# Attention with queries and keys padded to all 64 rows of a tile, and value products in four parts over two turns

## The chip, the cores and the metric

The kernel runs on the 8 cores of one Trainium2 chip, as one launch. Each core computes the whole of the first three layers for one of the two sequences (four cores hold the same one) and in the last layer its own 128 rows. The time is that of the slowest core in microseconds (us); less is better.

## The reference

The input `x` is (2, 512, 512) in float32. Four layers follow each other; each is a layer norm, an attention-like branch, a feed-forward branch, and `x + branch * silu(feed-forward)`. Two of them bear on this change. Layer 0 has 32 heads of 16 features with one key and value head for all:

```
q = (x @ wq).reshape(B, T, 32, 16);  k = x @ wk;  v = x @ wv
scores = einsum('bqhd,bkd->bhqk', q, k) / sqrt(16), causal
probs = softmax(scores)
out = einsum('bhqk,bkd->bqhd', probs, v).reshape(B, T, C) @ wo
```

Layer 2 has the same form with keys, values and biases for each head; the kernel runs both through one function. Layer 1 is a retention with 32 heads of 128 features, layer 3 a small attention over a core's own rows.

## The kernel before, in words

`attention` is called twice, for layer 0 (names `l0_`, `shared_kv=True`) and for layer 2 (`l2_`, `shared_kv=False`, `biased=True`). All products are made nearly exact by splitting each float32 operand in a high and a low part. For the scores the parts are stacked on the contraction: a head's 16 features stand three times, as high, low, high of the queries against high, high, low of the keys, which is 48 rows (`R3`). Two heads are a pair: one lies in partitions 0 to 47, the other in 64 to 111, and their matmuls run beside each other on the two halves of the array. Row 48 of each half (`MROW`) holds -1 with the keys and, once it is known, the row maximum with the queries, so that the product gives score minus maximum over 49 rows.

The 32 heads are 4 groups of 4 pairs. For each group a projection makes queries (and in layer 2 keys) for 8 heads, `store_queries` and `store_keys` write them to DRAM (`q_d`, `k_d`) in three DMAs of 256 KB each, and `load_pair(m)` reads pair m back into one of five slots of `qp` (and `kp`), one DMA for each head.

The loop is over turns n = -3 to 16. In turn n TensorE (PE) does the following, in this order; L numbers are lines of the kernel before:
- `cols(n, 0..2)` (L579): scores of pair n with the keys on partitions, from which ScalarE (ACT) takes the exponentials `exponentials(n, 0..2)` (L675) into `probs`;
- `rows(n+3, 0..2)` (L553, the mask products at L557): scores of pair n+3 with the queries on partitions, from which VectorE (DVE) takes the maxima (L758);
- `turn_maxima(n+2)` (L565): a transpose of the maxima of pair n+2, which DVE keeps (L765) and SyncE (SP) sends by DMA into row 48 of the pair's queries (L425). Right behind that, SP issues `load_pair(n+4)` (L417, L421);
- `values(quad, part)` (L596): two pairs are a quad; its four heads' value products run beside each other on four column strips of 32, in one bank, `PV_BANK`. They are done wholly in the even turn n = 2 quad + 2: 512 columns behind `rows(n+3, 1)` and 768 columns at the turn's end. They wait for GpSimd (POOL), whose `select` (L490) sets the upper triangle of `probs` to zero, and for ACT's copy of the quad before out of the bank (`parts`, L705).
- the projections of the next group in certain turns.

In turn 2 quad + 3 ACT copies the quad out and SP stores it (L468). When two quads are stored, SP reads their numerators and denominators back (L463, L464, turns 6, 10 and 14), and in turns 7, 11 and 15 ACT takes the logarithm and exponential of the denominators (L719, L721) and POOL multiplies and splits (`norm`, L498 to L502). Both stand ahead of that turn's `exponentials(n, 2)` on ACT and of `select(n)` on POOL. All engines work strictly in their own order. The waits are semaphore counts.

Of the kernel before, what the change touches and what calls it, by code (L numbers as in the profile page):

```python
# [282 lines left out]
def attention(core, name, first, oh, ol, last_heads, shared_kv, biased, load_ahead):  # L283
# [19 lines left out]
    R3 = 3 * E  # L303
    MROW = R3
# [13 lines left out]
    with Stage(core, name) as st:  # L318
# [16 lines left out]
        q_d = nc.dram_tensor(name + "_q", [G, U, 3, E, T], F32).ap()  # L335
# [23 lines left out]
        else:  # L359
# [4 lines left out]
            k_d = nc.dram_tensor(name + "_k", [G, U, 3, E, T], F32).ap()  # L364
# [21 lines left out]

        def values_at(n):

            return (n - 2) // 2 if n % 2 == 0 and n >= 2 else None

        def parts_at(n):

            return (n - 3) // 2 if n % 2 == 1 and n >= 3 else None

        @block.sync
        def _(sp):
# [13 lines left out]

            def load_pair(m):
                g, p = divmod(m, PG)
                if m >= QS:
                    sp.wait_ge(cols_scored, 3 * (m - QS) + 3)
                sp.wait_ge(q_stored[g], 48)
                for h in range(2):
                    sp.dma_start(f32(qp[64 * h:64 * h + R3, m % QS, :]), q_d[g, 2 * p + h]).then_inc(q_in[m % QS], 16)  # L417
                if not shared_kv:
                    sp.wait_ge(k_stored[g], 48)
                    for h in range(2):  # L420
                        sp.dma_start(f32(kp[64 * h:64 * h + R3, m % QS, :]), k_d[g, 2 * p + h]).then_inc(k_in[m % QS], 16)  # L421

# [10 lines left out]
            if not shared_kv:  # L433
                sp.wait_ge(k_ready, 1)
# [7 lines left out]
            for n in range(-LEAD, NP + 1):  # L442
# [34 lines left out]
        def _(pool):  # L477
# [26 lines left out]
            if not shared_kv:  # L504
                pool.memset(f32(kp[:, :, :]), -1.0).then_inc(k_ready, 1)
# [3 lines left out]
            for n in range(-LEAD, NP + 1):  # L509
                if split_at(n):  # L510
                    low_piece(*split_at(n))
                if n % 4 == 3 and n >= 7:
                    norm((n - 7) // 4)
                if 0 <= n < NP:
                    select(n)

        @block.tensor
        def _(pe):
# [18 lines left out]
            def rows(m, r):  # L537

                n = m - LEAD
                if r == 0:  # L540
                    pe.wait_ge(q_in[m % QS], 32 * (m // QS + 1))
                    if shared_kv:
                        pe.wait_ge(k_ready, 1)
                    else:
                        pe.wait_ge(k_in[m % QS], 32 * (m // QS + 1))
# [22 lines left out]
            def cols(m, r):  # L568
# [8 lines left out]
                for j, (k, off, size) in enumerate(rounds[r]):  # L577
                    for h in range(2):
                        last = pe.matmul(ps[:, b + h, off - rounds[r][0][1]:off - rounds[r][0][1] + size],  # L579
                                         kp[64 * h:64 * h + R3 + 1, keys(m), k * P:(k + 1) * P],  # L580
                                         qp[64 * h:64 * h + R3 + 1, m % QS, T - size:T], start=(j == 0),
# [3 lines left out]
            def values(quad, part):  # L585

                if part == 0:
# [4 lines left out]
                for k, off, size in ([(0, 0, 512)], [(1, 512, 384), (3, 896, 128), (2, 1024, 256)])[part]:  # L592
                    for h in range(4):
                        head = 4 * quad + h
                        v = vaug[:, 0, k, 0, :] if shared_kv else vaug[:, head // U % VS, k, head % U, :]
                        last = pe.matmul(ps[32 * h:32 * h + 32, PV_BANK, T - size:T], v,  # L596
                                         probs[:, head // 2 % PS, h % 2, off:off + size], start=(k == 0), stop=(k == 2),
                                         skip_group_check=True)
                if part == 1:
# [17 lines left out]
            for n in range(-LEAD, NP + 1):  # L617
# [4 lines left out]
                if 0 <= n + 2 < NP:  # L622
                    turn_maxima(n + 2)
                if 0 <= n < NP:
# [3 lines left out]
                if values_at(n) is not None:  # L628
                    values(values_at(n), 0)
# [17 lines left out]
                if values_at(n) is not None:  # L647
                    values(values_at(n), 1)

        @block.scalar  # L650
        def _(act):
# [6 lines left out]
            def high(kind, g, bank):  # L658
# [3 lines left out]
                if g >= 1:  # L662
                    act.wait_ge(q_stored[g - 1] if kind == 0 else k_stored[g - 1], 48)
# [33 lines left out]
            for n in range(-LEAD, NP + 1):  # L697
# [14 lines left out]
                if split_at(n):  # L712
                    split_high(*split_at(n))
                if n % 4 == 3 and n >= 7:
# [7 lines left out]
                if 0 <= n < NP:  # L722
                    exponentials(n, 2)
# [5 lines left out]
        def _(dve):  # L729
            def low(kind, g, bank):  # L730
# [3 lines left out]
                if g >= 1:  # L734
                    dve.wait_ge(q_stored[g - 1] if kind == 0 else k_stored[g - 1], 48)
# [1570 lines left out]
def laid_out(inputs):  # L2306
# [59 lines left out]
    d["minus"] = np.where(np.arange(P) % 64 == 48, -1, 0).astype(f32).reshape(P, 1)  # L2366
    d["tri"] = (i <= j).astype(f32)
# [41 lines left out]
```

## Time and profile before

| | us |
|---|---|
| median of three runs (1148.28 to 1157.09) | 1150.1 |
| the profiled execution | 1151.84 |
| its span, from the first to the last instruction on its slowest core (core 6) | 1150.1 |
| PE busy in it | 964.0 (84%) |
| DVE, ACT, POOL busy | 604.1, 453.4, 438.4 |
| spans of the eight cores | 1130.8 to 1150.1 |
| mean granted TensorE clock of the eight cores | 0.842 to 0.862 |

A row of a timeline begins with the start and the duration in us, then engine, line, operation, the tiles (out <- in) and a count where rows were merged; `[x <- y]` is the idle time ahead of it and what ended that. PEld is TensorE's load of stationary operands, SPq the queue of SP, which only issues DMAs. The granted clock is a share of 2.4 GHz, so 0.50 is 1.2 GHz, and a mean between is time at each of the two.

### The profile page before, as it was taken

How to read it: one execution, taken by the hardware profiler on the slowest of the kernel's cores; microseconds unless marked ns; L12 is line 12 of the kernel's file. 1: busy time of each engine (PE TensorE's matmuls, PEld its weight loads, DVE VectorE, ACT ScalarE, POOL GpSimd, SP SyncE). 2: the span in 40 equal slices, each digit the busy share in tenths (PEclk: the TensorE clock that was granted, in tenths of full speed). 3: DMA queues.
4: the chain of work that ended last, by engine and by line, in shares of the span. 5: the costliest groups of instructions: out<-in, count | busy, mean ns of one | idle time of the engine just before them, and what ended most of it. 6: DMA issues, size and time to landing. Idle time of an engine off the chain costs nothing. (4 is left out here: it accounts for less than half of the span.)

```text
span 1150.1 us, 13619 instructions; the slowest of 8 cores (1130.8 to 1150.1 us)
## 1 busy us (share of the span) xinstructions
PE 964.0 (84%) x4608; PEld 706.1 (61%) x4608; DVE 604.1 (53%) x1012; ACT 453.4 (39%) x933; POOL 438.4 (38%) x438
## 2 busy tenths in 40 slices
PE   4888967999668999999999999969477988867777
PEld 3654435887546777777777777756365754635447
DVE  4444323666466857676867676753624234213642
ACT  2133352454335454545464546354312234232232
POOL 0021344774255555564646464530121123132410
PEclk8677577999779999999999999989677588567865
DMA  2334221320334322222232322300153344212000
GB/s 70 92 111 116 91 81 65 136 102 0 103 104 107 83 83 83 83 83 83 83 83 83 83 83 83 92 0 1 36 169 92 101 126 128 69 38 83 0 24 9
DMA packets 49156, 90.32 MB, mean 79 GB/s; under 512 B 8160, under 2 KB 9184, under 8 KB 48320
## 3 DMA queue, kind: packets, MB, share of 16 engines
q1 hardware_dynamic: 49088, 89.46, 26.5%
q8 instruction: 37, 0.61, 0.2%
q14 instruction: 31, 0.25, 0.1%
HBM read 75.35 MB, written 13.96 MB: 78 GB/s over the span
## 5 line engine op out<-in xcount | busy, mean ns | idle before, releaser
L1787 POOL TENSOR_TENSOR ret_wl<-mix_pieces,ret_wh 128x512 fp32r<-128x512 f32 x116 | 150.3, 1318 | 86.3 <-ACT ret_wh L1680 86.3
L758 DVE TENSOR_REDUCE l_mcol<-banks 128x2 f32<-128x1024 f32 (+3 forms) x128 | 101.4, 820 | 114.9 <-PE banks L557 114.5
L675 ACT ACTIVATE l_probs<-banks 128x1024 f32<-128x1024 f32 (+1 forms) x96 | 83.3, 883 | 154.0 <-PE banks L579 153.7
L1861 DVE SCALAR_TENSOR_TENSOR ret_dec<-ret_rows,mix_lw,ret_limit 128x128 f32<-128x128 f32 x128 | 102.5, 860 | 10.0 <-DMA ret_rows<-decay_rows 9.5
L490 POOL TENSOR_SCALAR_AFFINE_SELECT l_probs<-l_probs 128x256 f32<-128x256 f32 x128 | 47.4, 406 | 125.6 <-ACT l_probs L675 125.6
L93 PE MATMUL banks<-xnT_high,ret_wh 128*128 128x512 f32 x196 | 87.9, 449 | 7.3 <-DVE ret_wl L1277 3.9
L1680 ACT ACTIVATE ret_wh<-mix_pieces 128x512 fp32r<-128x512 f32 x116 | 68.5, 623 | 43.6 <-PE banks L95 19.5
L553 PE MATMUL banks<-l_kp,l_qp 48*128 48x512 f32 (+3 forms) x256 | 51.4, 443 | 39.8 <-DMA l_kp<-l_k 16.5
L596 PE MATMUL banks<-l_probs,l_vaug 128*32 128x256 f32 (+3 forms) x512 | 62.7, 630 | 21.5 <-POOL l_probs L490 21.4
L94 PE MATMUL banks<-xnT_low,ret_wh 128*128 128x512 f32 x196 | 80.1, 409 | 0.0
L95 PE MATMUL banks<-xnT_high,ret_wl 128*128 128x512 f32 x196 | 80.0, 408 | 0.0
L93 PE MATMUL banks<-ret_wh,ret_yh 128*128 128x512 f32 x128 | 54.0, 422 | 24.9 <-DVE ret_yl L1896 24.9
L1801 POOL TENSOR_TENSOR ret_qT<-ret_rope_a,ret_rope_b 128x512 f32<-128x512 f32 x32 | 42.7, 1335 | 68.4 <-DVE ret_rope_b L1877 52.9
L480 POOL TENSOR_TENSOR l_wl<-mix_w,l_wh 128x512 fp32r<-128x512 f32 x16 | 20.2, 1271 | 124.2 <-ACT l_wh L656 124.2
L93 PE MATMUL banks<-ret_wh,xnT_high 128*128 128x512 f32 x144 | 62.8, 436 | 0.0
L553 PEld LDWEIGHTS banks<-l_kp,l_qp 48*128 48x128 f32 x256 | 29.9, 252 | 50.0 <-DMA l_qp<-l_q 24.7
L579 PE MATMUL banks<-l_qp,l_kp 49*128 49x512 f32 (+3 forms) x256 | 54.6, 476 | 4.4 <-ACT l_probs L675 2.0
L94 PE MATMUL banks<-ret_wl,xnT_high 128*128 128x512 f32 x144 | 57.6, 400 | 0.0
L95 PE MATMUL banks<-ret_wh,xnT_low 128*128 128x512 f32 x144 | 57.6, 400 | 0.0
L93 PE MATMUL banks<-ffn_weh,xnT_high 128*128 128x512 f32 x128 | 51.2, 400 | 7.3 <-POOL ffn_wel L855 7.0
L1696 ACT ACTIVATE ret_half_gate<-banks 128x512 f32<-128x512 f32 x36 | 21.5, 597 | 89.5 <-PE banks L95 77.2
L557 PE MATMUL banks<-l_maskr,identr 128*128 128x128 f32 (+1 forms) x192 | 56.6, 386 | 0.0
(351 smaller groups left out, 2351.2 us busy)
## 6 DMA issues: line engine op xcount, KB each, us to landing
mix_pieces<-in_l_gw SPq DMA_DIRECT2D x36, 256.0 KB, 3.0
mix_pieces<-in_l_q SPq DMA_DIRECT2D x32, 256.0 KB, 2.7
mix_pieces<-in_l_wo SPq DMA_DIRECT2D x32, 256.0 KB, 2.8
ret_rows<-decay_rows SPq DMA_DIRECT2D x32, 256.0 KB, 4.1
l_qp<-l_q SPq DMA_DIRECT2D x64, 96.0 KB, 2.3
layer_we<-in_l_we SPq DMA_DIRECT2D x6, 1024.0 KB, 7.3
l_q<-l_qh SPq DMA_DIRECT2D x16, 256.0 KB
mix_w<-in_l_wqkv SPq DMA_DIRECT2D x4, 768.0 KB, 5.0
```

Of the source, the lines that this page charges most:

```text
L93: pe.matmul(out, lh, rh, start=(start and c == 0), stop=False)
L94: pe.matmul(out, lh, rl, start=False, stop=False)
L95: last = pe.matmul(out, ll, rh, start=False, stop=(stop and c == n - 1))
L553: pe.matmul(ps[:, b + h, off:off + size], qp[64 * h:64 * h + R3, m % QS, i * P:(i + 1) * P], kp[64 * h:64 * h + R3, keys(m), 0:size], star ...
L557: last = pe.matmul(ps[:, b + h, col:col + blocks * P].rearrange("p (b n) -> p b n", n=P), core.identr[:, :], maskr[:, :].unsqueeze(1).broa ...
L579: last = pe.matmul(ps[:, b + h, off - rounds[r][0][1]:off - rounds[r][0][1] + size], kp[64 * h:64 * h + R3 + 1, keys(m), k * P:(k + 1) * P ...
L596: last = pe.matmul(ps[32 * h:32 * h + 32, PV_BANK, T - size:T], v, probs[:, head // 2 % PS, h % 2, off:off + size], start=(k == 0), stop=( ...
L675: act.activation(probs[:, m % PS, :, off:off + widths[r]], ps[:, b:b + 2, 0:widths[r]], ACT.Exp, scale=SCALE).then_inc(exp_done, 1)
L758: last = dve.reduce_max(mcol[:, m % 2, :, i], ps[:, b:b + 2, off:off + size], AX.X)
L1680: act.activation(parts(p)[0], w[:, i % RING, :], ACT.Copy).then_inc(w_high, 1)
L1787: pool.tensor_tensor(low_part, w[:, i % RING, :], f32(high_part), ALU.subtract).then_inc(w_low, 1)
L1861: last = dve.scalar_tensor_tensor(out=dec[:, s % 2, h, :], in0=rows[:, s % ROWS, h, :], scalar=lw[:, t, c:c + 1], in1=limit[:, :], op0=ALU ...
```

## The change

It has these parts.
- **64 rows.** `q_d` and `k_d` have a fourth block of 16 rows for each head. `store_pads` fills it once per group by a DMA from an input of zeros (for the queries) or of -1 in its first row and zeros (for the keys). A pair is then 128 rows in a piece: `load_pair` is one DMA for `qp` and one for `kp`, and the matmuls at L553 and L579 contract over 64 rows. The `memset` of `kp` is gone.
- **Values in four parts.** `values(quad, j)` with j = 0, 1 in the even turn, 2, 3 in the odd one; each turn has one part ahead of `cols(n, 1)` and one behind `rows(n+3, 1)`. The order of blocks is now 512, 128, 384, 256 columns.
- **What follows them.** The copy out of the bank and its store move to the next even turn, 2 quad + 4; the reading back of numerators and denominators moves from turns 6, 10, 14 to 7, 11, 15.
- **Order on ACT and POOL.** `exponentials(n, 2)` and `select(n)` now stand ahead of the logarithm, exponential and `norm` of turns 7, 11, 15.

```diff
+            def store_pads(g):
+                sp.dma_start(q_d[g, :, 3], ins["pads"][0]).then_inc(q_stored[g], 16)
+                if not shared_kv:
+                    sp.dma_start(k_d[g, :, 3], ins["pads"][1]).then_inc(k_stored[g], 16)
...
-                sp.wait_ge(q_stored[g], 48)
-                for h in range(2):
-                    sp.dma_start(f32(qp[64 * h:64 * h + R3, m % QS, :]), q_d[g, 2 * p + h]).then_inc(q_in[m % QS], 16)
+                sp.wait_ge(q_stored[g], 64)
+                sp.dma_start(f32(qp[:, m % QS, :]), q_d[g, 2 * p:2 * p + 2]).then_inc(q_in[m % QS], 16)
...
+        pieces = [(0, 0, 512), (3, 896, 128), (1, 512, 384), (2, 1024, 256)]
         def values_at(n):
-            return (n - 2) // 2 if n % 2 == 0 and n >= 2 else None
+            if n < 2:
+                return []
+            quad = (n - 2) // 2
+            return [(quad, j) for j in (range(4) if quad == NQ - 1 else ((0, 1), (2, 3))[n % 2])]
         def parts_at(n):
-            return (n - 3) // 2 if n % 2 == 1 and n >= 3 else None
+            return (n - 4) // 2 if n % 2 == 0 and n >= 4 else None
...
                 if q_product_at(n):
+                    store_pads(q_product_at(n))
                     store_queries(q_product_at(n))
...
-                if n % 4 == 2 and n >= 6:
-                    g = (n - 6) // 4
+                if n % 4 == 3 and n >= 7:
+                    g = (n - 7) // 4
                     for slot in range(2):
                         sp.wait_ge(parts_stored[slot], 16 * (g + 1))
...
(in tensor)
-                        pe.matmul(ps[:, b + h, off:off + size], qp[64 * h:64 * h + R3, m % QS, i * P:(i + 1) * P],
-                                  kp[64 * h:64 * h + R3, keys(m), 0:size], start=(j == 0), stop=False)
+                        pe.matmul(ps[:, b + h, off:off + size], qp[64 * h:64 * h + HALF, m % QS, i * P:(i + 1) * P],
+                                  kp[64 * h:64 * h + HALF, keys(m), 0:size], start=(j == 0), stop=False)
...
                 if 0 <= n + 2 < NP:
                     turn_maxima(n + 2)
+                for quad, j in values_at(n)[0:1]:
+                    values(quad, j)
                 if 0 <= n < NP:
                     cols(n, 1)
                 if n + LEAD < NP:
                     rows(n + LEAD, 1)
-                if values_at(n) is not None:
-                    values(values_at(n), 0)
+                for quad, j in values_at(n)[1:]:
+                    values(quad, j)
...
-                if values_at(n) is not None:
-                    values(values_at(n), 1)
...
(in scalar; in gpsimd select(n) moves in the same way ahead of norm)
+                if 0 <= n < NP:
+                    exponentials(n, 2)
                 if n % 4 == 3 and n >= 7:
                     g = (n - 7) // 4
                     act.wait_ge(parts_in, 32 * (g + 1))
...
-                if 0 <= n < NP:
-                    exponentials(n, 2)
```

TensorE, before, in layer 0: from the transpose of the maxima in the first turn with values (turn 2) to the same place one turn on. L596 are the value products, `32x512` is 32 output partitions by 512 columns.

```order
L565 MATMUL banks<-ident,l_mcol 8x128
L579 MATMUL banks<-l_qp,l_kp 128x384 x2
L579 MATMUL banks<-l_qp,l_kp 128x128 x2
L553 MATMUL banks<-l_kp,l_qp 128x384 x2
L553 MATMUL banks<-l_kp,l_qp 128x128 x2
L557 MATMUL banks<-l_maskr,identr 128x256 x2
L596 MATMUL banks<-l_probs,l_vaug 32x512 x4
L579 MATMUL banks<-l_qp,l_kp 128x256 x2
L553 MATMUL banks<-l_kp,l_qp 128x256 x2
L557 MATMUL banks<-l_maskr,identr 128x128 x2
L596 MATMUL banks<-l_probs,l_vaug 32x384 x4
L596 MATMUL banks<-l_probs,l_vaug 32x128 x4
```

The same place of the change, where the value products are L602, the transpose L571, `cols` L585 and `rows` L559.

```order
L571 MATMUL banks<-ident,l_mcol 8x128
L602 MATMUL banks<-l_probs,l_vaug 32x512 x4
L585 MATMUL banks<-l_qp,l_kp 128x384 x2
L585 MATMUL banks<-l_qp,l_kp 128x128 x2
L559 MATMUL banks<-l_kp,l_qp 128x384 x2
L559 MATMUL banks<-l_kp,l_qp 128x128 x2
L563 MATMUL banks<-l_maskr,identr 128x256 x2
L602 MATMUL banks<-l_probs,l_vaug 32x128 x4
L585 MATMUL banks<-l_qp,l_kp 128x256 x2
L559 MATMUL banks<-l_kp,l_qp 128x256 x2
L563 MATMUL banks<-l_maskr,identr 128x128 x2
```

The first part moved ahead of `cols(n, 1)`, and two of the four parts have left this turn for the next.

SP's queue, before, in layer 0 from turn 5 (query store of group 3) to turn 7. L399 to L402 store the queries, L468 a quad's parts, L463 and L464 read them back, L2245 is the load of weights of the next stage.

```order
L399 DMA l_q<-l_qh 8x16x512 [waits l0_q_high]
L400 DMA l_q<-l_qh 8x16x512
L402 DMA l_q<-l_ql 8x16x512 [waits l0_q_low]
L468 DMA l_parts<-layer_parts 128x512 [waits load_loaded]
L2245 DMA layer_we<-in_l_we 128x512
L425 DMA l_qp<-l_mrow 2x4x128 [waits l0_max_kept]
L417 DMA l_qp<-l_q 48x512 [waits l0_q_stored2,l0_cols_scored]
L417 DMA l_qp<-l_q 48x512
L463 DMA layer_numerators<-l_parts 128x1x512 [waits l0_parts_stored1,l0_parts_stored0]
L464 DMA layer_denominators<-l_parts 128x1x512
```

The same stretch of the change, one turn longer (L417 is now the store of the pads, L426 the pair load, L433 the maxima, L476 the parts, L471 and L472 the reading back).

```order
L417 DMA l_q<-in_pads 8x8192
L403 DMA l_q<-l_qh 8x16x512 [waits l0_q_high]
L404 DMA l_q<-l_qh 8x16x512
L406 DMA l_q<-l_ql 8x16x512 [waits l0_q_low]
L2251 DMA layer_we<-in_l_we 128x512
L433 DMA l_qp<-l_mrow 2x4x128 [waits l0_max_kept]
L426 DMA l_qp<-l_q 128x512 [waits l0_q_stored2,l0_cols_scored]
L476 DMA l_parts<-layer_parts 128x512 [waits load_loaded]
...
L426 DMA l_qp<-l_q 128x512 [waits l0_q_stored2,l0_cols_scored]
L471 DMA layer_numerators<-l_parts 128x1x512 [waits l0_parts_stored1,l0_parts_stored0]
L472 DMA layer_denominators<-l_parts 128x1x512
```

The parts went from ahead of the pair's load to behind it, and the reading back from turn 6 to behind the pair's load of turn 7.

## Rows read from the trace of the kernel before

**Rows 1.** Windows of both attention loops, core 6: us, busy by engine, PEclk, DMA, GB/s

```profile
53.00:166.00 113.00, 96.74 (x572) 54.09 (x572) 45.96 (x70) 45.86 (x59) 29.66 (x67) 0.69 0.34 99
872.00:1028.00 156.00, 132.09 (x746) 85.71 (x744) 49.70 (x75) 50.57 (x67) 35.82 (x72) 0.68 0.33 95
```

**Rows 2.** Timeline of PE in layer 0, turns 10 to 12

```profile
135.43 1.94 PE L596 MATMUL banks<-l_probs,l_vaug 128*32 128x512 f32 x8
137.29 0.58 PE L579 MATMUL banks<-l_qp,l_kp 49*128 49x256 f32 x2
...
138.63 2.79 PE L596 MATMUL banks<-l_probs,l_vaug 128*32 128x384 f32 x24
141.35 0.79 PE L579 MATMUL banks<-l_qp,l_kp 49*128 49x512 f32 x2
...
143.33 0.79 PE L579 MATMUL banks<-l_qp,l_kp 49*128 49x384 f32 x4
...
146.86 0.79 PE L579 MATMUL banks<-l_qp,l_kp 49*128 49x512 f32 x2
```

**Rows 3.** The same view in layer 2, turn 4, at the full clock

```profile
924.52 1.06 PE L596 MATMUL banks<-l_probs,l_vaug 128*32 128x512 f32 x8
925.51 0.39 PE L579 MATMUL banks<-l_qp,l_kp 49*128 49x256 f32 x2
```

**Rows 4.** Windows of single stretches, columns as in rows 1

```profile
126.00:130.00 4.00, 3.62 (x23) 2.10 (x22) 2.80 (x5) 2.99 (x4) 0.43 (x2) 0.93 0.00 1
130.00:154.00 24.00, 22.40 (x107) 11.74 (x107) 9.97 (x15) 8.86 (x11) 7.12 (x14) 0.50 0.37 113
...
977.00:1001.00 24.00, 22.03 (x114) 16.22 (x114) 4.44 (x7) 3.49 (x5) 1.60 (x5) 0.51 0.20 61
```

**Rows 5.** Waits of layer 0's loop: who waited for whom, us, times, longest

```profile
PE banks L553 <- DMA l_qp<-l_q: 8.9, 5, 4.1
...
PE banks L553 <- ACT l_probs L675: 2.6, 2, 1.6
```

**Rows 6.** The same of layer 2's loop

```profile
PE banks L596 <- POOL l_probs L490: 11.1, 3, 7.8
...
PE banks L553 <- DMA l_kp<-l_k: 4.9, 2, 2.4
...
PE banks L553 <- DMA l_qp<-l_q: 4.2, 1, 4.2
...
PE banks L553 <- ACT l_probs L675: 3.2, 4, 1.3
```

**Rows 7.** Timeline of layer 0, turns 9 and 10, all engines

```profile
126.52 1.02 ACT L675 ACTIVATE l_probs<-banks 128x1024 f32<-128x1024 f32 x1 [3.67 <-PE banks L579]
...
127.44 0.59 ACT L705 ACTIVATE layer_parts<-banks 128x512 f32<-128x512 f32 x1
...
129.25 0.80 SPq L417 DMA_DIRECT2D l_qp<-l_q  x2
...
131.89 0.29 PEld L553 LDWEIGHTS banks<-l_kp,l_qp 48*128 48x128 f32 x2 [1.60 <-DMA l_qp<-l_q]
```

**Rows 8.** Timeline of SP in layer 0, turns 5 and 6

```profile
99.52 1.34 SPq L468 DMA_DIRECT2D l_parts<-layer_parts  x1
...
103.08 1.45 SPq L417 DMA_DIRECT2D l_qp<-l_q  x2
...
107.67 0.59 SPq L464 DMA_DIRECT2D layer_denominators<-l_parts  x1
```

**Rows 9.** Waits of SP itself in layer 0's loop, columns as in rows 5

```profile
SPq L399 <- ACT l_qh L668: 12.6, 3, 6.7
```

**Rows 10.** Timeline at the end of layer 0's attention

```profile
167.93 0.64 ACT L719 ACTIVATE l_inverse<-layer_denominators 128x512 f32<-128x512 f32 x1
...
172.54 1.48 POOL L490 TENSOR_SCALAR_AFFINE_SELECT l_probs<-l_probs 128x256 f32<-128x256 f32 x4
174.08 4.14 PE L596 MATMUL banks<-l_probs,l_vaug 128*32 128x512 f32 x32 [8.09 <-POOL l_probs L490]
```

More of the change, by code:

```diff
@@ L414, in load_pair @@
                     sp.wait_ge(cols_scored, 3 * (m - QS) + 3)
-                sp.wait_ge(q_stored[g], 48)
-                for h in range(2):
-                    sp.dma_start(f32(qp[64 * h:64 * h + R3, m % QS, :]), q_d[g, 2 * p + h]).then_inc(q_in[m % QS], 16)
+                sp.wait_ge(q_stored[g], 64)
+                sp.dma_start(f32(qp[:, m % QS, :]), q_d[g, 2 * p:2 * p + 2]).then_inc(q_in[m % QS], 16)
                 if not shared_kv:
-                    sp.wait_ge(k_stored[g], 48)
-                    for h in range(2):
-                        sp.dma_start(f32(kp[64 * h:64 * h + R3, m % QS, :]), k_d[g, 2 * p + h]).then_inc(k_in[m % QS], 16)
+                    sp.wait_ge(k_stored[g], 64)
+                    sp.dma_start(f32(kp[:, m % QS, :]), k_d[g, 2 * p:2 * p + 2]).then_inc(k_in[m % QS], 16)
             def load_maxima(m):
@@ L432, in _ @@
                 sp.dma_start(vb[:, :], ins[name + "_bv"].partition_broadcast(P)).then_inc(bias_in, 16)
-            if not shared_kv:
-                sp.wait_ge(k_ready, 1)
+            store_pads(0)
             sp.wait_ge(w_low, NW)
@@ L511, in _ @@
                     low_piece(*split_at(n))
+                if 0 <= n < NP:
+                    select(n)
                 if n % 4 == 3 and n >= 7:
                     norm((n - 7) // 4)
-                if 0 <= n < NP:
-                    select(n)
         @block.tensor
@@ L579, in cols, with values @@
                         last = pe.matmul(ps[:, b + h, off - rounds[r][0][1]:off - rounds[r][0][1] + size],
-                                         kp[64 * h:64 * h + R3 + 1, keys(m), k * P:(k + 1) * P],
-                                         qp[64 * h:64 * h + R3 + 1, m % QS, T - size:T], start=(j == 0),
+                                         kp[64 * h:64 * h + HALF, keys(m), k * P:(k + 1) * P],
+                                         qp[64 * h:64 * h + HALF, m % QS, T - size:T], start=(j == 0),
                                          stop=(j == len(rounds[r]) - 1))
                 last.then_inc(cols_scored, 1)
-            def values(quad, part):
-                if part == 0:
+            def values(quad, j):
+                if j == 0:
                     pe.wait_ge(selected, 2 * quad + 2)
@@ L591, in values @@
                         pe.wait_ge(parts_kept, quad)
[L592 to L599, printed above, removed]
+                k, off, size = pieces[j]
+                for h in range(4):
+                    head = 4 * quad + h
+                    v = vaug[:, 0, k, 0, :] if shared_kv else vaug[:, head // U % VS, k, head % U, :]
+                    last = pe.matmul(ps[32 * h:32 * h + 32, PV_BANK, T - size:T], v,
+                                     probs[:, head // 2 % PS, h % 2, off:off + size], start=(j == 0), stop=(j == 3),
+                                     skip_group_check=True)
+                if j == 3:
                     last.then_inc(pv_done, 1)
@@ L2366, in laid_out @@
     d["minus"] = np.where(np.arange(P) % 64 == 48, -1, 0).astype(f32).reshape(P, 1)
+    pads = np.zeros((2, 8, 16, T), f32)
+    pads[1, :, 0] = -1
+    d["pads"] = pads
     d["tri"] = (i <= j).astype(f32)
```

19 lines of the change are left out of this document (8 added, 11 removed).

## The prediction

> **What bounds the kernel now.** I read the windows of the two attention loops first. They take 113 and 156 us [rows 1], and TensorE is busy for 97 and 132 us of them; DVE, ACT and POOL stay under half. So the loops hang on TensorE and on the waits that it meets in its own order. The granted clock in them is 0.69 and 0.68. Since it has two levels, 1.2 and 2.4 GHz, a share of (1 - 0.69) / 0.5 = 62% of the first loop and 64% of the second is at 1.2 GHz: 70 + 100 = 170 us.
>
> Then the timeline of PE, to price one turn. At 1.2 GHz turn 11, which has no value products, goes from 141.35 to 146.86, 5.5 us with no wait [rows 2]. The value products of a quad take 137.29 - 135.43 = 1.86 us for 512 columns and 141.35 - 138.63 = 2.72 us for 768. At 2.4 GHz the 512 columns take 0.99 us [rows 3]. A pair of turns is thus 2 x 5.5 + 4.6 = 15.6 us at 1.2 GHz.
>
> Last the waits of PE. In layer 0 it waits 8.9 us for query loads, the longest 4.1, and 2.6 us for exponentials [rows 5]. In layer 2 it waits 4.9 us for keys in two waits, 4.2 us for queries in one, 3.2 us for exponentials and 11.1 us for POOL, of which 7.8 us are one wait at the loop's end [rows 6]. A wait not only costs itself. It also thins TensorE's work, and the clock falls: from 977 us, after 2.4 us of waiting for keys, 24 us are at 0.51 [rows 4, 6]. But a wait isn't needed. Turn 9, with no value products, runs from 126 to 130 at a mean of 0.93, with 3.6 of 4 us busy, and the 24 us from 130 on are at 0.50 [rows 4].
>
> **The change part by part.** The sum is made against the profiled span of 1150.1 us. That execution took 1151.84, 0.2% over the median of 1150.1, so I use the same difference for the median.
>
> *64 rows.* The matmuls keep their number and their columns. Those over 49 rows and 48 rows cost the same by column, and the time went with the columns in all rows above, so I count 0 for the added rows. A pair's load is one DMA in place of two. The two issues take SP 0.80 us [rows 7], so the load lands 0.4 us earlier in layer 0 and about 0.8 in layer 2, where the second of the key issues was last. That counts only where PE waits for it: four long waits, -2 us. Each load carries a third more bytes, 64 KB per operand, which I put at 0.2 to 0.4 us each at the rate of a busy queue: +1. The pads are 256 KB more per group (512 in layer 2). They are issued just ahead of SP's wait for ACT's queries, which is 12.6 us in three waits [rows 9], so they cost nothing; without that cover each would delay the stores by the 1.3 us that such a DMA took in a full queue [rows 8]. Net -1.
>
> *The parts' store behind the pair's load.* Before the wait of 4.1 us in turn 7, SP issued the parts' store at 99.52 for 1.34 us, and only at 103.08 the pair [rows 8]. The store now comes behind the pair. In layer 2 the wait of 4.2 us has the same order ahead of it. I take 2 us off each: -4, with bounds 0 and -8.
>
> *Values in the odd turns.* An odd turn at 2.4 GHz is too short for its next pair. In turn 9 the load was issued at 129.25, and PE loaded it at 131.89 after 1.6 us of waiting [rows 7]. With half of the value products, the odd turn is longer by 2.3 us at 1.2 GHz and 1.2 at 2.4. This covers the waits of 2.6 [rows 5], 4.9 and one 1.3 of the 3.2 us [rows 6]: -8.8, with bounds -4 and -10.
>
> *More entries into the value products.* A line through 512 columns in 1.86 us and 768 in 2.72 has 3.36 ns per column and 0.14 us left per entry [rows 2]. Two more entries per quad, 16 quads: +4.5 us. The Trainium skill speaks against this part: "Mode switching requires drain" (TensorEngine Tiling (Array Packing), Key Properties), so each change between 64-row tiles and 32-column tiles empties the array. [...]
>
> *A new wait for the bank.* The first part of a quad now starts about where `cols(n, 1)` did, 1.98 us into the turn at 1.2 GHz [rows 2]. It needs ACT's copy of the quad before, which is now in the same turn, behind `exponentials(n, 0)`. Exponential and copy take from 126.52 to 128.03, 1.5 us [rows 7], behind 0.8 us of `cols(n, 0)`: 2.3 us or a little more. PE waits 0.3 to 0.6 us, 14 times: +6, with bounds +3 and +9. Queued behind it are `cols(n, 1)`, the next exponentials and the next maxima.
>
> *A later reading back.* Numerators and denominators are now read in turn 7 and are needed by ACT at its end; `exponentials(n+1, 0)` and the copy stand behind them, and PE waits for the copy. In turn 9 the pair's issue began 2.7 us behind the first exponential's start [rows 7]. Two issues of 0.6 [rows 8] and 2.2 us of landing (129.65 to 131.89) put the denominators at 2.7 + 0.4 + 1.2 + 2.2 = 6.5 us; then log and exponential take 1.3 [rows 10], 7.8 in all. The next first exponential is due after about 4.9 us at 2.4 GHz and 7.9 at 1.2: late by 2.9 or by nothing. In turn 7 of layer 2 three key stores stand ahead in the queue; a load behind such stores came 4 us late [rows 6, 8], so 7. I take 7 + 3 x 1 = +10 us, with bounds 0 and +18.
>
> *Exponentials and select ahead of the norm.* PE waited for POOL in layer 2 another 11.1 - 7.8 = 3.3 us in two waits [rows 6]; I count one of them, half, as behind a norm: -1.7. At the loop's end it is more. The last exponentials waited for log and exponential (from 167.93), and the last select, at 172.54, for POOL's norm; PE started at 174.08 [rows 10]. Now the exponentials can start at 168.0 and end at 168.6, select ends at 170.1, and the copy of the quad before, behind log and exponential, at 168.6 + 1.3 + 0.6 = 170.5. PE starts at about 170.6: -3.5 us per layer, -7 with layer 2's 7.8 us wait, bounds -2 and -10. With -1.7: -8.7.
>
> Sum without the clock: -1 - 4 - 8.8 + 4.5 + 6 + 10 - 8.7 = **-2.0 us**, ends about -20 and +20.
>
> *The clock.* No row shows value products in every turn. The bound on one side is no change. The bound on the other is that all 170 us at 1.2 GHz go to 2.4: a turn then takes about 4.9 us (the pair's load chain) in place of 7.8, 0.38 less: -65 us. The nearest rows are the stretches from 130 and from 977 [rows 4], 48 us. The first began in a turn without value products, the second after a wait that the longer odd turn covers. If these hold 2.4 GHz, 48 x 0.38 = 18 us go; of the rest some will rise (after the shortened 4.1 us wait) and some will fall (after the new waits). I take **-14 us**. Together 1150.1 - 2.0 - 14 = 1134.
>
> **Rivals.** *A. The clock holds through most of both loops.* Each turn then has dense value products and full rows, and the mean goes from 0.69 to about 0.9. For it: the clock fell in the sparsest turn, with hardly a wait. Against: waits of some 2 to 4 us stay at the group starts. 54 us at 1.2 GHz would be left of 170: 116 x 0.38 = -44, so about 1104.
>
> *B. The clock doesn't answer to the new order.* The two stretches stay as they are; only the -2 is left: 1148. For it: a stretch at 0.50 went on through 22.4 busy of 24 us, value products among them [rows 4]. The Trainium skill has such a rule: it is idle gaps between bursts of matmuls that bring the clock down (TensorE: Matmul & The Clock Gate, "Why this matters for your kernels"). The stretch from 977 agrees with it, the one from 130 doesn't.
>
> *C. Slower: the reading back stalls each odd-to-even change.* With the denominators late by the 7 us of layer 2's turn 7 also in the other three, the wait costs 28 us in place of 10; it decides where the load lands more than 3 us behind the next first exponential's due time. Each wait then drops the clock like that of 4.2 us, for some 8 us each, 4 x 8 x 0.38 = 12. 1148 + 18 + 12 = 1178, or half of it, 1163, where only layer 2 is hit. For it: SP's queue is in program order and PE has nothing to do in that time. Against: with three of the four no stores stand ahead.
>
> **How the numbers follow.** Forecast 0.42 (1122 to 1146), A 0.24, B 0.20, C 0.14. About 1% (11.5 us) is what a measurement can tell from no change. Faster by over that, under 1138.6: 0.9 of the forecast and all of A, with little of B: 0.62. Slower, over 1161.6: most of C and the end of B: 0.13. Within: 0.25. The range for 8 in 10 reaches from 1100 (most of A) to 1156 (all of B, little of C).
>
> **What would show it.** The windows of both loops: a mean clock over 0.75 speaks for the forecast, near 0.9 for A, 0.7 for B. PE's waits for keys and exponentials in odd turns gone; a wait of 0.3 to 0.6 us ahead of the first value product of even turns, put down to ACT's copy; log (L719 before) waiting for the denominators in turns 7 and 11, worst in layer 2; the last wait for POOL near 4 us. Wrong would be a slower 64-row matmul, or pads that delay the query stores.

## The result and the profile after

The changed kernel took **1160.0 us** (median of 14 runs), the kernel before 1153.4 on the same chip (14 runs). The ratio is 1.0065, 95% interval 1.0034 to 1.0096: slower by 0.65%, 7.5 us. The forecast of 1134 was wrong in direction, and the time lies outside the range. By the prediction's own bound of 1% it is no change. Some executions of every kernel run in a slower state, in which the cores of a die are granted a lower clock; the ratios and their intervals leave these out, the medians in us hold all executions.

The windows of both loops on the slowest core (columns as in rows 1):

```profile
52.00:172.00 120.00, 97.03 (x528) 51.85 (x527) 46.49 (x71) 43.30 (x55) 26.91 (x59) 0.64 0.34 97
880.00:1040.00 160.00, 121.34 (x698) 79.01 (x698) 50.06 (x75) 48.50 (x64) 34.28 (x68) 0.71 0.35 104
```

One core can mislead here. In the same two windows the mean over the eight cores went from 0.66 and 0.71 before to 0.72 and 0.74 after. From the first rows product to the last value product of both loops, and as a mean of the cores, PE's busy time fell from 264.2 to 256.0 us, and its idle time rose from 56.5 to 74.0. So the clock did rise a little, and waits took more than that back. The waits of PE in layer 0's loop say what (they answer to rows 5):

```profile
PE banks L602 <- ACT layer_parts L711: 14.0, 5, 6.5
PE banks L559 <- DMA l_qp<-l_q: 6.8, 4, 3.8
...
PE banks L602 <- POOL l_probs L498: 2.3, 2, 1.8
```

In layer 2's loop (they answer to rows 6):

```profile
PE banks L602 <- ACT mix_parts L711: 22.4, 3, 13.7
PE banks L559 <- DMA l_kp<-l_k: 9.1, 3, 6.1
PE banks L602 <- POOL l_probs L498: 5.8, 4, 2.0
PE banks L559 <- ACT l_probs L681: 1.9, 3, 0.7
```

The first value product of a quad (L602) now waits 36.4 us for the copy out of its bank (L711), in few and long waits (3.7 of it are at the end of layer 2's loop). The copy is itself not slow. ACT stood still ahead of it, by ACT's waits in the two loops:

```profile
ACT l_inverse L727 <- DMA layer_denominators<-l_parts: 10.9, 2, 6.0
```

```profile
ACT l_inverse L727 <- DMA mix_denominators<-l_parts: 18.3, 3, 12.1
```

One such place, turns 7 and 8 of layer 0, in the timeline:

```profile
115.75 1.02 ACT L681 ACTIVATE l_probs<-banks 128x1024 f32<-128x1024 f32 x1 [4.61 <-PE banks L585]
...
117.00 0.60 SPq L472 DMA_DIRECT2D layer_denominators<-l_parts  x1
...
118.53 0.60 ACT L681 ACTIVATE l_probs<-banks 128x512 f32<-128x512 f32 x1 [1.76 <-PE banks L585]
...
124.04 0.63 ACT L727 ACTIVATE l_inverse<-layer_denominators 128x512 f32<-128x512 f32 x1 [4.91 <-DMA layer_denominators<-l_parts]
...
125.24 1.01 ACT L681 ACTIVATE l_probs<-banks 128x1024 f32<-128x1024 f32 x1
...
126.14 0.59 ACT L711 ACTIVATE layer_parts<-banks 128x512 f32<-128x512 f32 x1
...
126.87 1.94 PE L602 MATMUL banks<-l_probs,l_vaug 128*32 128x512 f32 x8 [5.57 <-ACT layer_parts L711]
```

Read it from the bottom. PE waits 5.57 us for the copy at 126.14; the copy stands behind the exponentials at 125.24, these behind the logarithm at 124.04, and that waited 4.91 us for the denominators, which were issued at 117.00: 7.0 us from issue to use. In turns 11 and 12 it is the same with 6.50 us of PE's time, in layer 2 with 5.03. Worst is turn 7 of layer 2, behind the key stores:

```profile
981.89 0.63 SPq L413 DMA_DIRECT2D l_k<-l_kl  x1
...
983.92 1.34 SPq L472 DMA_DIRECT2D mix_denominators<-l_parts  x1
...
993.07 0.63 ACT L727 ACTIVATE l_inverse<-mix_denominators 128x512 f32<-128x512 f32 x1 [12.05 <-DMA mix_denominators<-l_parts]
...
995.17 0.59 ACT L711 ACTIVATE mix_parts<-banks 128x512 f32<-128x512 f32 x1
...
995.90 1.93 PE L602 MATMUL banks<-l_probs,l_vaug 128*32 128x512 f32 x8 [13.66 <-ACT mix_parts L711]
```

The four long waits are 5.57 + 6.50 + 13.66 + 5.03 = 30.8 us. What the change was to gain elsewhere is there too. At the loops' ends the last quad waits 2.45 and 3.72 us where it waited 8.09 [rows 10] and 7.8 us [rows 6]:

```profile
183.28 3.51 PE L602 MATMUL banks<-l_probs,l_vaug 128*32 128x512 f32 x21 [2.45 <-ACT layer_parts L711]
1049.97 2.67 PE L602 MATMUL banks<-l_probs,l_vaug 128*32 128x512 f32 x20 [3.72 <-ACT mix_parts L711]
```

### The profile page after: what moved, and what is told of

It is laid out like the page before. It is cut to its first block and busy times, and to the rows that moved or that the text cites. A ratio compares the mean times of both kernels' runs of the same rounds, so it can differ in the third digit from the quotient of the medians.

```text
span 1162.3 us, 13581 instructions; the slowest of 8 cores (1142.2 to 1162.3 us)
## 1 busy us (share of the span) xinstructions
PE 963.5 (83%) x4608; PEld 700.6 (60%) x4608; DVE 599.4 (52%) x1012; ACT 456.0 (39%) x933; POOL 437.2 (38%) x437
## 5 line engine op out<-in xcount | busy, mean ns | idle before, releaser
L764 DVE TENSOR_REDUCE l_mcol<-banks 128x2 f32<-128x1024 f32 (+3 forms) x128 | 101.4, 822 | 144.6 <-PE banks L563 144.2
L602 PE MATMUL banks<-l_probs,l_vaug 128*32 128x256 f32 (+3 forms) x512 | 69.3, 637 | 46.9 <-ACT mix_parts L711 22.4
L559 PE MATMUL banks<-l_kp,l_qp 64*128 64x512 f32 (+3 forms) x256 | 51.1, 442 | 30.9 <-DMA l_kp<-l_k 17.0
L585 PEld LDWEIGHTS banks<-l_qp,l_kp 64*128 64x128 f32 x256 | 28.6, 249 | 53.2 <-issue 39.3
L585 PE MATMUL banks<-l_qp,l_kp 64*128 64x512 f32 (+3 forms) x256 | 55.8, 485 | 2.5 <-DVE l_mcol L764 2.1
L559 PEld LDWEIGHTS banks<-l_kp,l_qp 64*128 64x128 f32 x256 | 30.7, 260 | 39.0 <-issue 25.6
## 6 DMA issues: line engine op xcount, KB each, us to landing
mix_pieces<-in_l_gw SPq DMA_DIRECT2D x36, 256.0 KB, 3.2
l_qp<-l_q SPq DMA_DIRECT2D x32, 256.0 KB, 3.4
mix_pieces<-in_l_q SPq DMA_DIRECT2D x32, 256.0 KB, 2.9
mix_pieces<-in_l_wo SPq DMA_DIRECT2D x32, 256.0 KB, 2.7
ret_rows<-decay_rows SPq DMA_DIRECT2D x32, 256.0 KB, 3.7
l_q<-l_qh SPq DMA_DIRECT2D x16, 256.0 KB
l_kp<-l_k SPq DMA_DIRECT2D x16, 256.0 KB, 3.4
```

Source lines behind the costliest of these rows:

```text
L559: pe.matmul(ps[:, b + h, off:off + size], qp[64 * h:64 * h + HALF, m % QS, i * P:(i + 1) * P], kp[64 * h:64 * h + HALF, keys(m), 0:size], ...
L764: last = dve.reduce_max(mcol[:, m % 2, :, i], ps[:, b:b + 2, off:off + size], AX.X)
```

## The experiments

The change does several things at once, so each run undoes one or does one alone. Two measures are given: the ratio to the kernel before on the same chip, and the length of the two attention loops (first rows product to last value product, mean over the eight cores of the one profiled execution), with the mean granted clock of the eight cores over the same two stretches. The ratio decides; the loops show where. The runs were made on several chips, so kernels are compared with each other by their ratios and not by the column of us.

| kernel | us | ratio (95%) | loops, us | clock |
|---|---|---|---|---|
| before | 1153.4 | | 145.4, 175.3 | 0.66, 0.72 |
| the change | 1160.0 | 1.0065 (1.0034 to 1.0096) | 144.2, 185.8 | 0.72, 0.74 |
| e1 change, normalisation a turn later | 1140.6 | 0.987 (0.983 to 0.992) | 131.2, 170.7 | 0.75, 0.77 |
| e2 before + order on ACT and POOL | 1140.5 | 0.987 (0.982 to 0.992) | 135.1, 165.5 | 0.71, 0.75 |
| e3 before + 64 rows | 1143.6 | 0.990 (0.985 to 0.995) | 140.9, 166.3 | 0.72, 0.80 |
| e4 e1 with 48 rows, two DMAs a pair | 1176.2 | 1.018 (1.013 to 1.023) | 147.7, 192.3 | 0.57, 0.63 |
| e5 e2 + e3 | 1128.2 | 0.979 (0.974 to 0.985) | 133.8, 159.9 | 0.73, 0.81 |
| e6 e3, loads of 64 rows, products over 48 | 1157.4 | 1.002 (0.999 to 1.006) | 146.2, 175.8 | 0.66, 0.71 |
| e7 e1, no value part ahead of `cols(n, 1)` | 1117.7 | 0.970 (0.966 to 0.974) | 126.9, 159.4 | 0.78, 0.81 |
| e8 before + reading back a turn later | 1182.7 | 1.024 (1.018 to 1.029) | 157.3, 189.3 | 0.64, 0.71 |
| e9 the change, no value part ahead of `cols(n, 1)` | 1146.9 | 0.989 (0.982 to 0.996) | 139.7, 173.2 | 0.73, 0.77 |
| e10 e7, one visit more, late | 1120.4 | 0.968 (0.963 to 0.973) | 126.2, 159.7 | 0.78, 0.81 |
| e11 e7, copy, reading back and normalisation early | 1121.7 | 0.968 (0.961 to 0.975) | 126.9, 154.2 | 0.77, 0.83 |
| e12 e1, early part in odd turns only | 1117.9 | 0.971 (0.968 to 0.975) | 126.6, 160.5 | 0.79, 0.81 |

**The late reading back.** e1 leaves the reading back where the change put it and moves what uses it one turn on, on POOL and alike on ACT:

```diff
-                if n % 4 == 3 and n >= 7:
-                    norm((n - 7) // 4)
+                if n % 4 == 0 and n >= 8:
+                    norm((n - 8) // 4)
```

> The change, with ACT's logarithm and exponential of the denominators and POOL's norm moved one turn on, to turns 8, 12 and 16, behind that turn's exponentials and select. Nothing else differs. Theory D (the denominators come late for turn 7's end, and PE waits for ACT's copy behind them): the four waits of 5.6, 6.5, 13.7 and 5.0 us ahead of the first value product of turns 8 and 12 fall to under 1 us each, some 27 us less on the core profiled. Some of that comes back as waits for pairs of the next group, whose loads these waits covered: 8 to 12 us. So 15 to 20 us faster than the change, 1140 to 1145 where before takes 1153. Theory K (the change is slower because the clock is no better in layer 0, mean 0.64, and the waits only stand where others would): within 5 us of the change, about 1155 to 1160, with the waits moved to the query and key loads.

The wait on the copy fell from 36.4 to 2.3 us (1.1 and 1.2), and the ratio from 1.0065 to 0.987: 1.9%, 22 us, more than the theory gave. e8 makes the opposite test, and puts only the late reading back into the kernel before:

```diff
-                if n % 4 == 2 and n >= 6:
-                    g = (n - 6) // 4
+                if n % 4 == 3 and n >= 7:
+                    g = (n - 7) // 4
```

> The kernel before with only the reading back of the mixed parts and denominators moved one turn later (turn 7 instead of 6 of each four), behind the maxima's transfer and the k store. Theory L (the late reading back is what made the change slower): ScalarE's Ln waits 10 to 18 us for the denominators at the first two places of a loop, and the time is 8 to 25 us above before, 1162 to 1178. Rival (in the order of before the value products stand late enough in the turn and the wait is absorbed): 1152 to 1160, the waits of Ln there but no wait of the first value product on the copy above 3 us.

It cost 2.4%, 27 us, somewhat over what was expected. Without value products at the head of a turn it is the rows products that stand, since the next exponentials are behind the logarithm; PE's waits in the two loops:

```profile
PE banks L553 <- ACT l_probs L675: 14.8, 3, 7.8
```

```profile
PE banks L553 <- ACT l_probs L675: 23.1, 6, 13.6
```

So with what uses them moved on as well (e1), or with this one move of two DMAs added to the kernel before (e8), the late denominators account for 22 to 27 us.

**The order on ACT and POOL.** e2 puts the last exponentials and the select ahead of the normalisation and changes nothing else. These are the lines of ACT; on POOL `select(n)` moves in the same way.

```diff
+                if 0 <= n < NP:
+                    exponentials(n, 2)
                 if n % 4 == 3 and n >= 7:
...
-                if 0 <= n < NP:
-                    exponentials(n, 2)
```

> The kernel before, with one part of the change alone: exponentials(n, 2) ahead of the logarithm and exponential on ACT, and select(n) ahead of norm on POOL, in turns 7, 11 and 15. The reading back stays in turns 6, 10 and 14. The sum of the prediction gives -7 for the two ends of the loops and -1.7 within: 8 to 9 us faster than before, 1144 to 1146, with the waits of 8.1 and 7.8 us for POOL ahead of the last value products down to about 4. If the last turns hang on something else (the bank's copy, the clock), 0 to 3 us.

A gain of 1.3%, 15 us, from four moved lines. The last quad's wait for POOL is 3.9 and 4.2 us in the two loops, from 8.09 and 7.8 [rows 6, 10], which is some 8 us; the rest goes with a clock of 0.71 and 0.75 in place of 0.66 and 0.72.

**64 rows.** e3 does only this part, with its pads and its one DMA a pair; the lines of its products:

```diff
-                        pe.matmul(ps[:, b + h, off:off + size], qp[64 * h:64 * h + R3, m % QS, i * P:(i + 1) * P],
-                                  kp[64 * h:64 * h + R3, keys(m), 0:size], start=(j == 0), stop=False)
+                        pe.matmul(ps[:, b + h, off:off + size], qp[64 * h:64 * h + HALF, m % QS, i * P:(i + 1) * P],
+                                  kp[64 * h:64 * h + HALF, keys(m), 0:size], start=(j == 0), stop=False)
```

> The kernel before with the other part alone: pads, one DMA per pair and operand, matmuls over 64 rows; value products, copies, reading back and norm as before. The prediction put this at -1 us. Theory R (full rows raise the granted clock): mean clock in both loops from 0.68 to 0.75 or more and 10 us or more faster, about 1143. Theory L (the clock doesn't see them, but a load of 256 KB lands in 3.4 us in place of 2.3 and the stores carry a third more): the waits for query and key loads grow by about 1 us at each group start and at each short odd turn, 10 waits, so 3 to 8 us slower, 1156 to 1161, with the clock unchanged.

1.0% faster, which the waits don't give: as a mean of the cores PE's waits for loads are longer in it (14.4 and 11.9 us in the two loops, from 11.8 and 11.1). What differs is the clock, 0.72 and 0.80. e6 takes e3 and undoes the lines above alone, so that all loads and pads stay and the added rows are in SBUF but not contracted.

> The kernel before with the pads, the 64 row tiles in DRAM and one DMA a pair, but with score products that still contract over rows 0 to 47 (rows) and 0 to 48 (columns), the others unread. Theory W (the 10 us of the 64 rows come of what TensorE contracts, by the clock that it is granted): the gain is gone, 1150 to 1158 us, mean granted clock of the two loops near 0.66 and 0.71 as before. Rival T (they come of fewer DMA issues and queue slots): 1140 to 1147 as with 64 rows contracted, with the clock of the loops near 0.73 and 0.80 all the same.

The gain is gone, and the clock is that of the kernel before to a hundredth. One profiled execution doesn't decide this alone: over the whole span and the executions that the ratios are taken from the mean granted clock is 0.868 in e3 beside 0.848 in the kernel before on the same chip, and 0.848 in e6 beside 0.849. The durations are the same at either level of the clock. First e3, then e6, each at 1.2 and at 2.4 GHz:

```profile
59.80 0.80 PE L554 MATMUL banks<-l_kp,l_qp 64*128 64x512 f32 x2
68.22 0.51 PE L554 MATMUL banks<-l_kp,l_qp 64*128 64x512 f32 x2
```

```profile
61.70 0.80 PE L555 MATMUL banks<-l_kp,l_qp 48*128 48x512 f32 x2 [0.36 <-DMA l_qp<-l_q]
71.28 0.50 PE L555 MATMUL banks<-l_kp,l_qp 48*128 48x512 f32 x2
```

The 15 or 16 added rows, which are zero in the queries, cost nothing that shows in a matmul, and with them more of the loop is granted 2.4 GHz. In the other direction, e4 is e1 with 48 and 49 rows, and also with two DMAs a pair and without pads.

> As the first kernel of this call (four parts, norm a turn later) but with 48 and 49 rows and two DMAs per pair, as before. Theory L (64 rows cost 3 to 8 us through their loads): that much faster than the first kernel, 1136 to 1140. Theory R (64 rows are what holds the clock): a clock lower by 0.03 or more in both loops than in the first kernel, and 5 to 10 us slower than it, about 1150.

It is 3.1% slower than e1, far more than either theory gave, with 0.57 and 0.63 in place of 0.75 and 0.77. The value products spread with an early part, but without the full 64 rows, are granted less than in the kernel before. In e6 the loads and pads alone changed the time by 0.2%, within its interval, so nearly all of the 3.1% is put down to the rows; with spread products this wasn't tested by itself.

**Do they add?** e5 is e2 and e3 together.

> The kernel before with the two parts of the change that each gave 10 to 13 us alone (64 rows with pads and one DMA a pair; last exponentials and select ahead of the normalisation), and without the spread of the value products and the later reading back. Theory S (what these two give adds up, and the rest of the change gives it back): about 1153.8 - 13.3 - 10.2 = 1130 us, 1125 to 1136, and lower than any kernel so far. Rival (both remove the same lost time, for instance by the same rise of the clock): 1137 to 1143, no better than either alone.

They do: 0.979, where 1.3% and 1.0% make 0.977. What is left to explain is that e1, which has the same two parts and the spread value products as well, is 0.8% slower than e5 (each ratio is known to about 0.5%).

**The spread.** In the change each turn visits the value products twice, so a quad has four visits (the kernel before has two). e7 puts both parts of a turn behind `rows(n+3, 1)`, two visits a quad.

```diff
-                for quad, j in values_at(n)[0:1]:
-                    values(quad, j)
...
-                for quad, j in values_at(n)[1:]:
+                for quad, j in values_at(n):
                     values(quad, j)
```

> The change with the later normalisation (1140.6), its value parts still in both turns of a quad but all behind the second rows product, so that one visit a turn is left of two in the even turns, and the first value part no longer comes where the exponentials and the select must be ready early. Theory Q (the spread costs by where its first part stands: it waits on the select and comes early): 1133 to 1138 us and the waits of the first value product for the select under 2 us in all of a loop. Theory V (it costs by the number of returns to the value products' tile shape): 8 visits fewer a loop by 0.14 us is 2 us, so 1137 to 1140. Rival (the spread costs nothing, what two parts give does not add up): 1139 to 1142.

0.970, 20 us better than e1 and the best so far, better than all three ranges. The waits for the select didn't fall under 2 us as theory Q had it; they are 5.2 and 5.0. (The expectation speaks of two visits in even turns only; it is two in every turn of e1, and the last quad of a loop isn't split, so 14 visits fewer a loop.) It changed two things, the number of visits and the place of the first. e10 adds a late visit in the even turns, three a quad (not as many as the change, against what its expectation says):

```diff
-                for quad, j in values_at(n):
+                for quad, j in values_at(n)[0:1 if n % 2 == 0 else 2]:
                     values(quad, j)
...
                     rows(n + LEAD, 2)
+                for quad, j in values_at(n)[1 if n % 2 == 0 else 2:]:
+                    values(quad, j)
```

> The one-entry kernel (1117.7) with the second part of the even turns moved behind the last rows product, so that TensorE visits the value products in as many places a quad as in the change (two in the even turn, one in the odd), but none early. Theory N (the number of visits costs): 1135 to 1143 us. Theory P (the early place costs, the number does not beyond 0.14 us each): 1116 to 1124 us.

0.968: the number of visits costs nothing to be measured. e12 keeps the early visit of e1 in odd turns, where it waits for nothing, and drops it in even ones:

```diff
-                for quad, j in values_at(n)[0:1]:
+                for quad, j in values_at(n)[0:n % 2]:
```

> The kernel with the later normalisation (1140.6), its early value part kept in the odd turns, where it waits for nothing, and both parts of the even turns behind the second rows product. Theory G (the early part cost 20 us because in the even turns it stands behind the select and the copied bank): 1117 to 1124 us, as with no early part at all. Theory O (it costs because any value product ahead of the second column product delays the exponentials): at least half of the loss is left, 1127 to 1140 us.

0.971. So, within the intervals, all of the loss sits in the early part of the even turns, which starts a new quad and stands behind the select of the turn before and the copy of its own turn. In e1 PE waits for POOL there 5.8 and 9.0 us in the two loops, in e12 4.9 and 4.7. That is less than the 18 us between the two times. As a mean of the cores PE's idle time in the two loops is 20.9 and 31.4 us in e1, 21.9 and 30.9 in e12, so it is the same; its busy time is 110.3 and 139.3 against 104.7 and 129.6 us. The same products take longer, at 0.75 and 0.77 of the clock against 0.79 and 0.81. The early part costs by the clock and not by waits, and what of it lowers the clock (the select, the bank, or its place in the turn) wasn't separated further.

**Both together.** e9 is the change with the early parts moved as in e7, and the late denominators left.

> The change as it was, with its normalisation in the turn of the reading back, but with both value parts of a turn behind the second rows product. Theory P (the early first part is what lets the late denominators stop TensorE, since it asks for the copied bank at the start of the turn): the wait on the copy falls under 10 us in both loops together and the time is that of the one-entry kernel with later normalisation or little above it, 1118 to 1128 us. Theory A (two separate costs that add: 23 us for the early part as between the two kernels with later normalisation, 19 us for the reading back): 1160 - 23 = 1137 us, 1132 to 1142. Rival (the late denominators stop the exponentials instead, as in the kernel before with only the reading back moved): over 1145 us.

0.989. In time that is theory A's sum taken by ratios: 1.0065 less the 1.75% of the early part (e1 beside e7) is 0.989, so the two costs add. The waits are as the rival had them: the exponentials stop PE instead. Its waits in the two loops:

```profile
PE banks L559 <- ACT l_probs L679: 9.3, 2, 5.1
```

```profile
PE banks L559 <- ACT l_probs L679: 19.5, 5, 12.8
```

Where the value products stand does not shield TensorE from ACT. Against e7 the late denominators cost 1.9% again.

**A version ahead.** e11 is e7 with copy and store in the odd turn, reading back in turn 6 and normalisation in turn 7 of each four, as before, but the copy behind the last exponentials of the odd turn.

> The one-entry kernel with the copy of the mixed parts and their store in the odd turn behind the last exponentials, reading back at turn 6 and normalisation at turn 7 of each four as in the kernel before. Theory R (with the reading back a turn ahead the normalisation costs nothing in either turn, and at the ends of the loops a quarter less is left over): 1112 to 1118 us, the denominators landed before Ln at most places. Rival (the copy waits on the value parts of its own turn and delays the next exponentials, or the store and reading back stand ahead of a pair's load): 1122 to 1135 us with waits of the rows products for their loads above those of the one-entry kernel.

0.968, no different from e7 within the intervals, though the second loop is 5 us shorter in its profile. e7, e10, e11 and e12 beat the kernel before by 2.9 to 3.2%, and e5, which doesn't touch the value products, by 2.1%.

## Why the prediction was wrong

From the ratios the change is order -1.3%, 64 rows -1.0% (together -2.1 measured, e5), spread with its early part +0.8% (e1 beside e5), late reading back +1.9% (the change beside e1): +0.6%. These steps lie between neighbouring kernels, so they add up by construction, and each is known to 6 or 8 us.

In the prediction's own terms, forecast against measured: order and 64 rows -9.7, measured -24; the store, odd-turn, entry and clock terms, which are the spread without its early part, -22.3, measured -11 (e7 beside e5); the wait for the bank, which is the early part, +6, measured +20 (e1 beside e7); the late reading back +10, measured +22. That is -16 against +7. Two steps failed, each by 12 to 14 us: the late reading back and the early part. The gain of the spread itself was put 11 us too high. The gains of the 64 rows and of the order were 14 us larger than forecast, and that was luck: without it the change would have been about 2% slower.

- **A later reading back, +10.** This is the first step that failed. It measured 22 us in the change and 27 alone, over its upper bound of 18. Three of the four places were put at 1 us each and showed 5.0 to 6.5 us of PE waiting, the fourth at 7 and showed 13.7. The mechanism was right, link by link. What was wrong is one number: the landing was taken as 2.2 us, from the load of a pair. Why the denominators land later than a pair no run separates. The load in question stood in the trace of before. It was issued at 107.67 [rows 8], and this row of ACT in the kernel before ended its wait for it:

```profile
113.60 0.63 ACT L719 ACTIVATE l_inverse<-layer_denominators 128x512 f32<-128x512 f32 x1 [2.09 <-DMA layer_denominators<-l_parts]
```

  That is 5.9 us from the issue's start, 5.3 from its end; in the change it was 5.0 to 9.2 from the start. With 5.3 for 2.2 the prediction's own sum gives 10.9 us in place of 7.8, and the next exponentials, due at 4.9 to 7.9, late by 3.0 to 6.0. It also had a sign that went unread: with a turn's head start the denominators were already 2.09 us late.
- **64 rows, -1.** It measured -11 us. The working counted columns and DMAs, "0 for the added rows", and that part holds for each matmul. The clock wasn't weighed, and that is what the rows gave (e3 beside e6). The load alone is worth nothing (e6), and its landing grew from 2.3 to 3.4 us at the median, not by 0.2 to 0.4.
- **Exponentials and select ahead of the norm, -8.7.** -15 (e2). At the ends 5.6 and 4.1 us were saved in the change where 7 were forecast; in e2 the surplus goes with the higher clock.
- **The parts' store behind the pair's load, -4.** Turn 7 of layer 0 waited 1.84 us after 4.1. This term held in that place.
- **Values in the odd turns, -8.8.** Little of it was found. PE's waits ahead of the rows products for pairs and exponentials, over both whole loops and as a mean of the cores, fell from 27.0 to 20.6 us, and of these 6.4 us the store's term is to take 4.
- **More entries, +4.5.** Two more visits a quad, in 14 quads and not 16, as the last of each loop isn't split. One more measured within 0.2% of nothing, twice (e10, e12 beside e7). By the Trainium skill a change of tile shape must empty the array (TensorEngine Tiling (Array Packing), Key Properties); these runs show no cost of it over their intervals.
- **A new wait for the bank, +6.** This is the second step that failed. The waits were smaller than forecast (2.3 us in e1), but the early part in even turns cost 18 us in all (e1 beside e12), over its upper bound of 9. PE was idle no longer for it and busy 15 us longer, at a lower clock. The term counted waits alone.
- **The clock, -14.** It rose by 0.02 to 0.06 in the change. The reason given, value products in every turn, holds in part: without the early part they took it from 0.73 to 0.78 in layer 0 and left it at 0.81 in layer 2 (e7 beside e5). With the early part and 48 rows it fell to 0.57 and 0.63 (e4). The larger reason is the 64 rows.

The windows that the prediction read, 113 and 156 us [rows 1], leave out both ends of each loop, which are 145 and 175 us long in the kernel before; among what they leave out are two waits for keys at the head of layer 2's, 11.6 us together.

**The rivals.** A didn't come: 0.72 and 0.74, not 0.9. B had the clock unmoved and no long stall; both missed. C named the mechanism and nearly its size (28 us of stalls, 30.8 measured), and gave 1163 to 1178; the time came 3 us under it, and by the ratio it was 7.5 us over the kernel before where C had 13 or more. It started from a sum that held 9.7 us for 64 rows and the order on ACT, which gave 24, and that held 6 for the early part, which cost 18 to 20. Its chance of 0.14 was too low because it was argued that no stores stand ahead in three of four places. They need none.

The clock rule that rival B leaned on, that idle gaps between bursts bring the clock down (the Trainium skill, TensorE: Matmul & The Clock Gate, "Why this matters for your kernels"), can't be all of it by these runs. e3 and e6 have the same order, loads and columns and wait 26.3 and 22.9 us for loads (both loops, mean of the cores), and were granted 0.72 and 0.80 against 0.66 and 0.71: more to the one that waits longer.

## What to carry to other kernels

When a load is moved closer to its use, price it by its own row from issue to landing, not by another load's, and look at what is queued behind the waiting instruction: here a logarithm for heads already finished held up exponentials and copy of the main loop, and TensorE with them. Put work that can be late behind the work that feeds TensorE, on ACT and POOL alike; it was worth 1.3% in four lines. Where the granted clock is low, try contraction over all the rows of the tile with zeros in the spare ones, and start a group of products that must wait only where its inputs have long been ready.

## What the runs showed of the hardware

- **The granted clock answers to the rows contracted.** 64 rows in place of 48 or 49, with nothing else changed (e3 beside e6), raised it from 0.66 and 0.71 to 0.72 and 0.80 and took 1.2% off, with zeros in the added rows of the queries and equal durations at each level. With the value products spread, 64 rows with their loads were worth 0.57 and 0.63 to 0.75 and 0.77, and 3.1% (e4 beside e1).
- **A load's time from issue to use depends on which it is.** The denominators took 5.9 us before and 5.0 to 9.2 after, pairs of queries 2.3 and 3.4 at the median, by the DMA part of the page of the kernel before and after:

```profile
l_qp<-l_q SPq DMA_DIRECT2D x64, 96.0 KB, 2.3
```

```profile
l_qp<-l_q SPq DMA_DIRECT2D x32, 256.0 KB, 3.4
```

- **Loops in which the idle time is equal within 1 us can differ by 6 us of busy time in layer 0 and 10 in layer 2** (e1 and e12), so the sum of waits is not enough to compare two orders of the same work.
